# Attention products right behind the feature maps, and one projection behind the GELU matmuls, in a 12-stage fp32 kernel

**Profile.** How to read it: one execution, slowest core, us unless ns; L and a number is a source line. 1 busy time by engine, 2 the same in 40 slices (tenths; PEclk the granted TensorE clock), 3 DMA queues, 4 the chain that set the end, 5 groups by cost and what they waited for, 6 DMA issues and landing times.

```text
span 4742.2 us, 66046 instructions
## 1 busy us (share of the span) xinstructions
PE 4016.6 (85%) x15980; PEld 2244.7 (47%) x15980; DVE 3495.9 (74%) x11308; ACT 3081.0 (65%) x5650; POOL 1515.0 (32%) x2846
## 2 busy tenths in 40 slices
PE   3488757999999999999999999993878559999965
PEld 2266643444444444444444444442555436666644
DVE  4588658888878788888787887875657945565578
ACT  1355425999989899999898998991222225555532
POOL 1222122444444444444344443442100023333310
PEclk9787768999999999999999999996989769999987
DMA  2011101000000000000000000000000001111100
GB/s 55 18 23 25 25 0 23 1 19 5 1 22 3 15 10 1 19 5 8 17 1 19 5 1 21 3 1 0 0 0 0 0 27 38 36 38 40 41 1 18
DMA packets 132031, 69.71 MB, mean 15 GB/s; under 512 B 92345, under 2 KB 124814, under 8 KB 129316
## 3 DMA queue, kind: packets, MB, share of 16 engines
q1 hardware_dynamic: 124020, 52.62, 4.6%
q10 hardware_dynamic: 7600, 12.58, 0.7%
HBM read 52.39 MB, written 12.80 MB: 14 GB/s over the span
## 4 chain that ended last, share of the span: by engine, by line
PE 55%; DVE 17%; ACT 11%; issue 9%; DMA 3%; POOL 2%; SPq 1%; ACTq 1%; DVEq 0%; POOLq 0%
PE bank L1807 19%; PE bank L1822 7%; PE bank L1851 5%; PE bank L2579 4%; PE bank L1861 3%; DMA packed_dram<-arena 3%; PE bank L2612 2%; PE bank L643 2%; ACT L1945 2%; ACT arena L1899 2%; ACT arena L1902 2%; ACT arena L1898 2%; ACT arena L1911 2%; PE bank L2639 1%; PE bank L673 1%
## 5 line engine op out<-in xcount | busy, mean ns | idle before, releaser
L1807 PE MATMUL bank<-arena 128*128 128x512 f32 x3072 | 1423.5, 596 | 12.1 <-DVE arena L1988 7.6
L1807 PEld LDWEIGHTS bank<-arena 128*128 128x128 f32 x3072 | 587.0, 191 | 757.4 <-issue 727.2
L2048 POOL TENSOR_SCALAR arena<-arena 128x256 f32<-128x256 f32 x1024 | 479.0, 478 | 1192.8 <-DVE arena L1981 1192.8
L1822 PE MATMUL bank<-arena 128*128 128x512 f32 x1024 | 526.5, 606 | 64.9 <-DVE arena L2011 64.6
L1970 DVE SCALAR_TENSOR_TENSOR arena<-arena 128x256 f32<-128x256 f32 x1024 | 393.8, 421 | 196.5 <-ACT arena L1899 189.4
L2011 DVE SCALAR_TENSOR_TENSOR arena<-arena 128x256 f32<-128x256 f32 x1024 | 491.5, 524 | 14.5 <-issue 14.5
L1988 DVE SCALAR_TENSOR_TENSOR arena<-bank,bv,arena 128x256 f32<-128x256 f32 x1024 | 445.2, 472 | 0.0
L1898 ACT ACTIVATE arena<-bank,bqk 128x512 f32<-128x512 f32 x512 | 348.0, 680 | 79.1 <-PE bank L1807 70.2
L1981 DVE SCALAR_TENSOR_TENSOR arena<-bank,bq,arena 128x512 f32<-128x512 f32 x512 | 384.3, 751 | 18.0
L1911 ACT ACTIVATE arena<-arena,const_table 128x512 f32<-128x512 f32 x512 | 374.5, 731 | 0.0
L2590 DVE TENSOR_REDUCE arena<-bank 128x2 f32<-128x512 f32 x256 | 176.3, 689 | 261.1 <-PE bank L2581 260.9
(11 more groups left out here) (372 smaller groups left out, 7563.2 us busy)
## 6 DMA issues: line engine op xcount, KB each, us to landing
arena<-packed_dram SPq DMA_DIRECT2D x48, 192.0 KB
arena<-packed_dram ACTq DMA_DIRECT2D x16, 576.0 KB
arena<-diag_dram SPq DMA_DIRECT2D x16, 256.0 KB, 3.9
arena<-in_L_attn_Wk_dram SPq DMA_DIRECT2D x16, 256.0 KB, 3.4
arena<-in_L_attn_Wq_dram SPq DMA_DIRECT2D x16, 256.0 KB, 4.1
arena<-in_L_attn_Wv_dram SPq DMA_DIRECT2D x16, 256.0 KB, 4.4
arena<-in_L_attn_Wo_dram SPq DMA_DIRECT2D x8, 512.0 KB, 3.8
arena<-in_L_attn_W_dram SPq DMA_DIRECT2D x16, 256.0 KB, 2.8
```

The costliest lines, as they stand in the source:

```text
L1807: nc.tensor.matmul(bank[:, RING1[m % 5], :], w1p[k][:, i * P:(i + 1) * P], zT_of(g), start=True, stop=True).then_inc(a1_proj.sem, 1)
L1822: nc.tensor.matmul(bank[:, 6, :], wo1[:, i, :], a1_att[:, i % 4, :], start=(i == 0), stop=(i == NB1 - 1)).then_inc(a1_outd.sem, 1)
L2048: last = nc.gpsimd.tensor_scalar(a, a, 1.0, a1_ksum[:, i % 4, b:b + 1], ALU.add, ALU.mult)
```

**Old kernel.**

| what | value |
|---|---|
| time, median of 3 runs | 4744.23 us (4743.96 to 4760.37) |
| the profiled execution: its time, its span | 4743.96 us, 4742.2 us |
| busy over the span: PE, DVE, ACT, POOL | 85%, 74%, 65%, 32% |
| one pass in `attn1`, 2120.00 to 2157.40 us: busy PE, DVE, ACT, POOL | 36.73, 31.24, 34.69, 16.17 us, granted clock 1.00 |
| the load of the exp table (L1945) in two passes that follow each other | starts at 2134.06 and 2171.47 us |
| the projections (L1807) | 3072 matmul records, 1423.5 us busy |
| the output matmuls (L1822) | 1024 records, 526.5 us busy, 64.9 us idle before them, 64.6 of it for DVE L2011 |
| slot 1 of one pass: start of the projections (L1807); of ScalarE's exp (L1898), which waited for them | 2150.85 us; 2151.99 us |
| slot 6 of one pass: output matmul of block 2 (L1822) | starts at 2140.43 us, after 0.67 us idle for DVE L2011 |

**Computes.**

```python
def _L1_attn_ref(x, Wq, bq, Wk, bk, Wv, bv, Wo, bo, ln1_s, ln1_b, W1, b1, W2, b2, ln2_s, ln2_b):
    B, H, D, K, F = (8, 16, 128, 64, 512)
    ...
    def _feature_map(x):
        return jax.nn.elu(x) + 1.0
    n, s, _ = x.shape
    for i in range(B):
        residual = x
        Q = _feature_map(jnp.einsum('nsd,hdk->nshk', x, Wq[i]) + bq[i])
        Kf = _feature_map(jnp.einsum('nsd,hdk->nshk', x, Wk[i]) + bk[i])
        V = jnp.einsum('nsd,hdk->nshk', x, Wv[i]) + bv[i]
        KV = jnp.sum(Kf * V, axis=1)
        sumK = jnp.sum(Kf, axis=1)
        Z = 1.0 / (Q * sumK[:, None] + 1e-06)
        att = Q * KV[:, None] * Z
        att = att.reshape(n, s, H * K)
        y = jax.nn.gelu(att @ Wo[i] + bo[i])
        x = _layer_norm(y + residual, ln1_s[i], ln1_b[i])
        residual = x
        h = jax.nn.gelu(x @ W1[i] + b1[i])
        h = jax.nn.gelu(h @ W2[i] + b2[i])
        x = _layer_norm(h + residual, ln2_s[i], ln2_b[i])
    return x
```

**Patch.** On TensorE, slot 5 used to issue the k and q projections of block 5, then three of the MLP's matmuls, then the v projection; now only k stands in front of the three, and q and v behind them. On VectorE, slots 2 and 7 used to run `att_dve` (of blocks 7 and 4) in front of `feature_dve`; now all slots run it right behind. Neither the instructions nor the buffers nor the semaphores change.

```diff
                 for w in range(NB1):
-                    pe.append((0, proj_pe(w, "kq" if w == 5 else "kqv")))
+                    pe.append((0, proj_pe(w, "k" if w == 5 else "kqv")))
...
                     if w == 5:
-                        pe += [(2, h_pe((1, 2, 3))), (0, proj_pe(5, "v")), (3, turn_in_pe(1))]
+                        pe += [(2, h_pe((1, 2, 3))), (0, proj_pe(5, "qv")), (3, turn_in_pe(1))]
...
-                    if w in (2, 7):
-                        of(dve, att_dve, w - 3)
                     dve.append((0, feature_dve(w)))
+                    of(dve, att_dve, w - 3)
                     if w == 0:
                         dve.append((2, norm_stats_dve(0)))
-                    if w not in (2, 7):
-                        of(dve, att_dve, w - 3)
```

**Effect.** The kernel now needs 1.2% more time.

| | before | after |
|---|---|---|
| time, median | 4744.09 us (4737.8 to 4760.37, 4 runs) | 4802.64 us (4797.86 to 4804.57, 4 runs) |
| span of the profiled execution | 4742.2 us | 4796.2 us |
| one steady pass of `attn1` (from one load of the exp table to the next) | 37.41 us | 38.41 us |
| first to last of the 64 loads of the exp table | 797.28 to 3196.19 us: 2398.91 us | 806.19 to 3259.84 us: 2453.65 us |
| granted clock, mean | 0.917 | 0.923 |

The ratio is 1.0118, 95% interval 1.01 to 1.0137: slower, 58.6 us by the medians. 54.7 us of it lie between the first and the last of those table loads, so in the passes of `attn1` (the spans of the two profiled executions differ by 54.0 us in all). From the second layer on each pass takes 1.00 us more, except the one that takes in a change of layer; those differ by -1.2 to +1.8 us, 0.1 us on average.

What follows compares the result with a forecast made beforehand. The prediction took ScalarE's sequence to bound attn1's loop, with TensorE nearly full. Its terms, 64 x (0.9 + 0.45) = 86 us with the others zero, gave 4830 us, range 4785 to 4855.

Steps and rivals of the forecast that it cites:

- ScalarE's sequence closes the loop: In attn1's pass of 37.4 us, ScalarE's sequence sets the loop, standing still only where others hold it; TensorE is nearly full.
- Slot 2: VectorE: block 7's product behind block 2's features delays TensorE's matmul and ScalarE's exp of slot 4: 0.45 us a pass.
- Slot 0: VectorE: block 5's product in front of the norm's statistics makes ScalarE's norm and all behind it 0.9 us later each pass.
- Block 4's product behind the features in slot 7: VectorE: the gap takes the product, and its matmul comes 1 us later: zero cost.
- the q projection behind the MLP's matmuls: TensorE: block 5's 0.86 us projection moves behind matmuls waiting for ScalarE; 0.67 us idle absorbs most: zero cost.
- The way it could have ended on the other side: attn1: TensorE's 36.7 us set the pass, both delays vanish in 0.7 us of room: 4750 us; within 0.5% 0.09.
- The sum: Over 64 passes of attn1, 0.9 + 0.45 us each: 86 us more, 4830 us.

**Why the prediction of a slower kernel was right, and where its sum was too large.**

The prediction was 4830 us, 86 us more than before; measured were 4802.64 against 4744.09 us, 58.6 us more, inside the range of 4785 to 4855 us.

**The main cause.** Two VectorE products moved onto paths that ScalarE's loop waits for, one behind the other. In slot 0 the product of block 5 went in front of the norm's statistics and made ScalarE's norm 0.51 us late; in slot 2 the product of block 7 went behind the features of block 2, made TensorE wait for it, and so made the exp of slot 4 another 0.47 us late. A steady pass (one group of 512 tokens) grew from 37.41 to 38.41 us. With slot 0 put back alone it was 37.90 us, with slot 2 put back alone 37.95 us, with both put back 37.42 us (4744.37 us, the kernel before 4751.87 us on the same chip), and with these two moves as the only change of the kernel before 38.45 us (4807.39 us on that chip). The two add up.

**That ScalarE's sequence closes the loop, with TensorE nearly full: right.** TensorE was busy 36.74 of 37.41 us, yet the pass grew with the same 98 matmul records in it, and ScalarE's waits in a pass grew from 2.3 to 3.1 us. In the before trace each link begins with little or no slack: the statistics as the features end, GpSimd 0.2 us behind VectorE's last step of the statistics, and the norm 0.03 us behind GpSimd's last step, after 0.62 us of idling.

**Slot 2, where the product of block 7 behind the features was to make TensorE and then ScalarE's exp late, sized at 0.45 us: right,** 0.46 to 0.49 us measured (the prediction's own starts give 0.48). The product fits into VectorE's gap of 0.9 us, as predicted, but its reader on TensorE stood 0.5 us ahead of the gap's end. The output matmul waited 0.75 us, the first projection behind it paid 0.1 us for its weights in the open, and the exp had 0.23 us of slack behind the start of its projections (1.37 us behind it before, 1.14 us when it waits).

**Slot 0, where the product of block 5 was to make the norm late by its own time, sized at 0.9 us: too large; this is the term that failed.** It took the delay of the statistics, 0.95 us by the trace, for that of the norm, which came only 0.51 us late. Between the two stand four small GpSimd steps (the norm's rstd), and the way from statistics to norm took 4.05 us before and 3.61 us after. Nearly all of that is the second step. It took 0.67 us in the kernel before, where it ran beside block 5's product and the features behind that:

```profile
2153.30 0.22 POOL L2070 TENSOR_SCALAR arena<-arena 128x4 f32<-128x4 f32 x1 [1.10 <-DVE arena L2027]
...
2153.59 0.67 POOL L2071 TENSOR_SCALAR arena<-arena 128x4 f32<-128x4 f32 x1
...
2153.78 0.42 DVE L1970 SCALAR_TENSOR_TENSOR arena<-arena 128x256 f32<-128x256 f32 x1
...
2154.12 0.08 DVE L1970 DVE_READ_ACCUMULATOR arena<-arena 128x1 f32 x1
```

It ended at 2154.26 us, when VectorE had come through the product and the first instruction of the next features and read its accumulator. In the kernel after it took 0.26 us, beside one L1970 (from 2232.40 to 2232.83 us). It was 0.67 us again when slot 0 alone was put back, and 0.26 us when slot 2 alone was: the order of VectorE's steps in slot 0 decides it. The Trainium skill, page "SBUF — State Buffer", section "SBUF: two separate sides", says that a VectorE instruction with two SBUF inputs and a GpSimd instruction that reads SBUF take a shared pair of ports as an exclusive lock, for the whole instruction. The product and L1970 have two SBUF inputs, and 0.67 us instead of 0.26 agrees with it in kind. The trace doesn't follow it in all: the step was held past the start of L1970 at 2153.78 us, so over more than one instruction, while the first rstd step, from 2153.30 us beside the same product, took 0.22 us. A run with the product moved into slot 1, so that other two-input instructions ran beside the rstd, shows that part of the delay moves along instead of vanishing: the second step fell to 0.28 us, the first rose from 0.22 to 0.47 us. That the cause is this lock is not shown: no run changes the lock alone.

**Block 4's product behind the features in slot 7, and the q projection behind the MLP's matmuls, put at zero: right for the two together.** With only these two changed the pass was 37.40 to 37.44 us. Nor do they add anything on top: the pass was 38.45 us without them and 38.41 us with them. No run has one of them alone. The q projection made TensorE stand idle 0.58 us in front of the MLP's matmuls. As forecast, the idle time before block 2's output matmul took up most of its 0.86 us: that matmul started 0.19 us later behind the table load (6.56 us instead of 6.37), and the exp of slot 7 not at all (9.98 us in both).

**The way it could have ended on the other side** was that TensorE's own 36.7 us set the pass and both delays vanish in 0.7 us of room. TensorE had that room in sum, but its output matmul in front of slot 4's projections still waited 0.75 us, and the pass grew by 1.00 us.

**The sum** used 1.35 us for 64 passes. With the measured 1.00 us it gives 64 us; the passes of the first layer (0.5 us on average) and those over a change of layer (0.1 us) grew by less, which leaves 54.7 us between the first and the last load of the exp table. The medians differ by 58.6 us; the other 4 us aren't explained.

**What to carry to other kernels.**

Filling a neighbour's idle gap with a step is free only for the engine that has the gap: look up who reads the step's result and when, and carry that delay on to the next place where the loop's engine has slack (here 0.23 us on ScalarE at slot 4). Where a step goes in front of another, its time is the delay of the second, but not of what comes behind that: small GpSimd steps between the engines changed their own duration here with the order of VectorE's steps (0.67 and 0.26 us), so read their durations in both neighbourhoods before adding. A loop read link by link from the starts and the idle times before them gave the sign and the places; averages (TensorE 85% busy) would have pointed to TensorE.

**What the runs showed of the hardware that I had not expected.**

A GpSimd `tensor_scalar` on 4 elements a partition took 0.19 to 0.26 us in most places and 0.67 us while VectorE ran several instructions with two SBUF inputs back to back. In the run with block 5's product in slot 1, a step that started 0.01 us after such an instruction took 0.47 us, about until that instruction's end. The long steps ended just behind the start of one of VectorE's instructions: the one of 0.67 us 0.14 us behind it, that of 0.47 us 0.13 us.

A larger step changed too: over the whole kernel the 1024 scalings of the queries (L2048) took 478 ns each before and 510 ns after the change, though they are the same instructions. With slots 0 and 2 put back, so that slot 7 and the q projection alone were changed, they took 493 ns; with slot 2 alone put back 514 ns, with slot 0 alone put back 494 ns, and with only slots 0 and 2 changed 499 ns. So slot 0's order accounts for 16 to 21 ns, slot 7 with the q projection for 11 to 15 ns, and slot 2's order for 4 ns at most. Which instruction beside them does it isn't shown.
